# New slot tables for the three attention stages of a fused cross-attention / decoder-block kernel, and an earlier fetch of the kept context in the third

### What does this kernel compute?

```python
def _L0_xattn_ref(q, k, v, add_attn, mask, w_q, w_k, w_v, w_o, ln_g, ln_b):
    qh = (q @ w_q).reshape(B, L, 16, 64).transpose(0, 2, 1, 3)   # kh, vh alike
    attn = jnp.einsum('bhqd,bhkd->bhqk', qh * scale, kh) + add_attn
    attn = jnp.where(mask == 0, NEG_INF, attn)
    attn = jax.nn.softmax(attn, axis=-1)
    out = jnp.einsum('bhqk,bhkd->bhqd', attn, vh)
    out = out.transpose(0, 2, 1, 3).reshape(B, L, 16 * 64) @ w_o + residual
    return layernorm(out) * ln_g + ln_b

def _L1_xattn_ref(x, memory, mask, ...):
    x = _ln(x + _mha(x, x, sa_..., mask), ln1_g, ln1_b)
    x = _ln(x + _mha(x, memory, ca_..., None), ln2_g, ln2_b)
    h = jax.nn.relu(_linear(x, ff_w1, ff_b1))
    return _ln(x + _linear(h, ff_w2, ff_b2), ln3_g, ln3_b)

x = _L0_xattn_ref(x, ctx_1024, ctx_1024, side, key_mask, ...)
x = _L1_xattn_ref(x, ctx_1024, pair_mask, ...)
```

### What was edited?

Only the three tables change: slots of many steps move by a quarter of a slot to a few slots. C_TAKE goes from 12.5 to 16 slots ahead of its batch; it stays one fetch of 2 MB, and the last value projection that reads the context before it, V(1,1) of CA, goes from slots 44.5 to 47.5 to slots 35 to 38.5. No operation is added or removed. The core of the diff (what is not shown moves by similar steps):

```diff
 WIDE = {
-    "TILE": (1, 2, 3, 4),
-    "SENT": (1, 1.5, 2.5, 4.25),
-    "PV": (8.75, 8.75, 10.25, 10.25),
-    "R_COPY": 5.5,
-    "R_STORE": 6.5,
-    "SCALE": 11.5,
+    'TILE': (1, 2, 4.25, 3.5),
+    'SENT': (1, 2, 2.5, 4.75),
+    'PV': (10.75, 10.75, 10.75, 10.75),
+    'R_COPY': 6,
+    'R_STORE': 6.75,
+    'SCALE': 11,
...
-        ("V", 1, 0): ((4.5, 5, 6.5, 6.5), 7.5, 8.5),
+        ('V', 1, 0): ((4.5, 5, 7.5, 6.5), 7.5, 8),
...
-    "LOAD_RES": (41.5, 41.5, 43, 45),
+    'LOAD_RES': (37.5, 37.5, 39, 41),
...
 SECOND = {
-    "TILE": (1, 2, 3, 4),
-    "SENT": (1, 2, 3, 5.6),
-    "PV": (8, 8.5, 10, 10),
-    "R_LOAD": 9.5,
-    "SCALE": 11.5,
-    "GROUP_HI": (24.5, 13.5, 12, 13.5),
-    "GROUP_LO": (25, 13.5, 13.5, 13.5),
+    'TILE': (1, 2, 3.25, 4),
+    'SENT': (1, 2, 3.5, 5.6),
+    'PV': (8, 8, 10, 10),
+    'R_LOAD': 9,
+    'SCALE': 12,
+    'GROUP_HI': (22.5, 12.5, 12, 12.5),
+    'GROUP_LO': (24.5, 13, 13, 13),
...
 THIRD = {
-    "TILE": (1, 2.25, 3, 4),
-    "SENT": (1.25, 2, 3, 5.6),
-    "PV": (8.5, 8.5, 9, 10),
-    "R_LOAD": 9.5,
-    "SCALE": 11.5,
-    "STACK": ((-2.5, -2.5, -2), (-5, -5, -5)),
+    'TILE': (1, 2.25, 3, 4),
+    'SENT': (1.5, 2.25, 3.25, 5.85),
+    'PV': (8.75, 8.75, 10.25, 10.25),
+    'R_LOAD': 8.5,
+    'SCALE': 12,
+    'STACK': ((-2.5, -2.5, -2), (-4.5, -4.5, -4.5)),
...
-        ("V", 1, 1): ((44.5, 45.5, 46.5, 47), 47.5, 47.5),
+        ('V', 1, 1): ((35, 36, 37, 38), 38.5, 38.5),
...
-    "SQUARE": (79.5, 83.5, 95, 100),
+    'SQUARE': (81, 85, 96.5, 101),
...
-    "C_TAKE": -12.5,
+    'C_TAKE': -16,
 }
```

More of the change, by code:

```diff
@@ L185 @@
 WIDE = {
-    "TILE": (1, 2, 3, 4),
-    "SENT": (1, 1.5, 2.5, 4.25),
-    "PV": (8.75, 8.75, 10.25, 10.25),
-    "RECIP": 4.5,
-    "R_TURN": 5,
-    "R_COPY": 5.5,
-    "R_STORE": 6.5,
-    "R_LOAD": 8,
-    "SCALE": 11.5,
[L195 to L198, removed]
[12 rows of a table removed]
-    },
-    "OUT": ((41, 41.5, 41.5, 41.5), (42, 42, 42, 42), (43.5, 43.5, 43.5, 43.5), (47, 47, 48, 48)),
-    "X_HI": (-12.5, -12.5, -12, -11),
-    "X_LO": (-12, -12, -11, -9),
@@ L229 @@
-    "SIDE": (-1.5, 0, 1, 1.5),
-    "LOAD_MASK": -12,
-    "ROWMASK": -4.5,
+    'TILE': (1, 2, 4.25, 3.5),
+    'SENT': (1, 2, 2.5, 4.75),
+    'PV': (10.75, 10.75, 10.75, 10.75),
+    'R_TURN': 5,
+    'RECIP': 4.5,
+    'R_STORE': 6.75,
+    'R_LOAD': 8,
+    'SCALE': 11,
+    'GROUP_HI': 12.5,
+    'GROUP_LO': 12.5,
+    'STACK': ((-1.5, -1, -1), (-4.75, -3.25, -4.75)),
+    'JOB': {
[12 rows of a table added]
+    },
+    'OUT': ((41, 41.5, 41.5, 41.5), (42, 42, 42, 42), (43.5, 43.5, 43.5, 43.5), (47, 47, 48, 48)),
@@ new lines @@
+    'X_HI': (-12.5, -12.5, -12, -11),
+    'X_LO': (-12, -11.75, -11.25, -8.75),
+    'LOAD_X': (-20.5, -19, -18.5, -12.5),
+    'C_HI': (-11.5, -10.25, -8.25, -7.25),
+    'C_LO': (-10.5, -10, -8.5, -7),
+    'LOAD_C': (-19.5, -19, -11.7, -10),
+    'C_KEEP': (1.75, 2.75, 4.25, 4.75),
+    'LOAD_RES': (37.5, 37.5, 39, 41),
+    'RES': (40, 41, 42, 43),
+    'OUT_SUM': (42, 42.5, 44.5, 48.5),
+    'STATS': (42, 43.5, 46, 48.5),
+    'VAR': (42, 44.5, 49, 51.5),
+    'CENTRE': (42, 44.5, 46, 50.5),
@@ L232 @@
+    'NORM': (42.5, 46.5, 50.5, 52),
+    'STORE': (42, 47.5, 52, 53),
+    'LOAD_SIDE': (-3.5, -2, -1.5, -0.5),
+    'SIDE': (-1.5, -1.5, 0, 1.5),
+    'LOAD_MASK': -10.5,
+    'ROWMASK': -3.5,
+    'R_COPY': 6,
 }
 SECOND = {
-    "TILE": (1, 2, 3, 4),
-    "SENT": (1, 2, 3, 5.6),
-    "PV": (8, 8.5, 10, 10),
[L238 to L241, removed]
-    "R_LOAD": 9.5,
-    "SCALE": 11.5,
-    "GROUP_HI": (24.5, 13.5, 12, 13.5),
-    "GROUP_LO": (25, 13.5, 13.5, 13.5),
@@ L246 @@
-    "STACK": ((-2.5, -2.5, -2), (-5, -5, -5)),
-    "JOB": {
[12 rows of a table removed]
-    },
[L261 to L274, removed]
+    'TILE': (1, 2, 3.25, 4),
+    'SENT': (1, 2, 3.5, 5.6),
+    'PV': (8, 8, 10, 10),
+    'R_TURN': 5.5,
+    'RECIP': 5,
+    'R_STORE': 7,
+    'R_LOAD': 9,
+    'SCALE': 12,
+    'GROUP_HI': (22.5, 12.5, 12, 12.5),
+    'GROUP_LO': (24.5, 13, 13, 13),
+    'STACK': ((-2.5, -2.5, -2), (-5, -5, -5)),
+    'JOB': {
[12 rows of a table added]
+    },
+    'OUT': ((75.5, 76, 76.5, 77), (77.5, 79, 80, 81), (93, 93.5, 94.5, 95), (95.5, 97.5, 98, 98.5)),
@@ new lines @@
+    'X_TURN': (-16, -14, -13.5, -11.5),
+    'X_HI': (-15.25, -13.75, -13.25, -11.25),
+    'X_LO': (-14.5, -13, -12.5, -10.5),
+    'LOAD_X': (-31, -29.25, -27.25, -15.85),
+    'LOAD_RES': (41, 43, 48.5, 52),
+    'RES': (60, 63, 64.5, 71.5),
+    'OUT_SUM': (78.5, 82.5, 95.5, 99),
+    'SQUARE': (79.5, 83.5, 96.5, 100),
+    'VAR': (80.5, 84.5, 97.5, 101),
+    'CENTRE': (82.5, 86.5, 99.5, 103),
+    'GAIN': (83.5, 89.5, 101, 105.5),
+    'NORM': (84.5, 90, 101.5, 105),
+    'STORE': (85.5, 92, 103.5, 107),
@@ L275 @@
+    'R_COPY': 6,
 }
 THIRD = {
-    "TILE": (1, 2.25, 3, 4),
-    "SENT": (1.25, 2, 3, 5.6),
-    "PV": (8.5, 8.5, 9, 10),
[L282 to L285, removed]
-    "R_LOAD": 9.5,
-    "SCALE": 11.5,
[L288 to L291, removed]
[12 rows of a table removed]
-    },
-    "OUT": ((75.5, 76, 77, 78), (79, 80, 81, 82), (92.5, 93, 94, 94.5), (96, 96.5, 97.5, 98.5)),
-    "X_TURN": (-16, -13.5, -13, -11),
@@ new lines @@
+    'SENT': (1.5, 2.25, 3.25, 5.85),
+    'PV': (8.75, 8.75, 10.25, 10.25),
+    'R_TURN': 5.5,
+    'RECIP': 5,
+    'R_STORE': 6.5,
+    'R_LOAD': 8.5,
+    'SCALE': 12,
+    'GROUP_HI': (22.5, 13, 12, 13.5),
+    'GROUP_LO': (24.5, 14.5, 13.5, 13.5),
+    'STACK': ((-2.5, -2.5, -2), (-4.5, -4.5, -4.5)),
+    'JOB': {
[12 rows of a table added]
+    },
+    'OUT': ((75.5, 76, 77, 78), (79, 80, 81, 82), (92.5, 93, 93.5, 93.5), (94.5, 95.5, 97.5, 98)),
+    'X_TURN': (-15.5, -13, -12.5, -10.5),
+    'X_HI': (-15.25, -13.25, -12.75, -10.75),
@@ L320 @@
+    'X_LO': (-14.75, -13, -12.5, -10.5),
+    'LOAD_X': (-31.5, -29.5, -28, -16.1),
+    'LOAD_RES': (36, 38, 42, 45),
+    'RES': (60.5, 63, 64.5, 71.5),
+    'OUT_SUM': (78.5, 82.5, 95, 99),
+    'SQUARE': (81, 85, 96.5, 101),
+    'VAR': (80.5, 84.5, 97, 102.5),
+    'CENTRE': (83, 87, 99.5, 105),
+    'GAIN': (83.5, 89.5, 100.5, 105),
+    'NORM': (86, 90, 102.5, 106.5),
+    'STORE': (86, 91.5, 102.5, 106.5),
+    'C_TAKE': -16,
+    'R_COPY': 6,
 }
```

### Where does the old version spend its time?

One profiled execution on the slowest core, in us unless ns is written; L12 is line 12 of the kernel. 1 busy time (PEld: TensorE's weight loads), 2 busy tenths in 40 slices (PEclk: granted clock), 3 DMA queues, 4 the chain that ended last, 5 costly groups with the idle time before them and its releaser, 6 DMA issues.

```text
span 3905.8 us, 63149 instructions
## 1 busy us (share of the span) xinstructions
PE 3702.4 (95%) x20204; PEld 2737.4 (70%) x20204; DVE 2694.4 (69%) x5754; ACT 2191.7 (56%) x4852; POOL 1853.7 (47%) x1853
## 2 busy tenths in 40 slices
PE   8999999999999998999999998999999989999999
PEld 6666766666666665666676766666666658888887
DVE  6666656577776777888888887888888863444434
ACT  6555555555554546877778777777777752111111
POOL 5444444344443434766666655666666532112101
PEclk9999999999999999999999999999999999999999
DMA  6777767555555566766676657776666783122210
GB/s 197 205 200 220 218 196 217 153 152 147 149 141 145 145 191 183 184 180 175 177 186 182 153 157 199 185 181 175 166 169 177 197 215 95 60 61 77 66 30 33
DMA packets 893544, 618.99 MB, mean 158 GB/s; under 512 B 649504, under 2 KB 700192, under 8 KB 892192
## 3 DMA queue, kind: packets, MB, share of 16 engines
q1 hardware_dynamic: 879248, 573.00, 55.1%
q10 hardware_dynamic: 13968, 41.95, 3.2%
HBM read 222.84 MB, written 238.29 MB: 118 GB/s over the span
## 4 chain that ended last, share of the span: by engine, by line
PE 64%; DVE 11%; issue 7%; ACT 7%; DMA 5%; POOL 4%; SPq 2%; DVEq 0%; ACTq 0%; POOLq 0%
PE psV L1625 9%; PE psJ L1521 8%; PE psJ L1523 7%; PE psJ L1522 7%; PE psT L1597 6%; PE psS L1576 4%; POOL QS L2462 3%; PE psS L1522 3%; PE psS L1521 3%; PE psS L1523 3%; PE psS L1572 2%; ACT PR L1898 2%; PE psT L1521 2%; PE psT L1523 2%; PE psT L1522 2%
## 5 line engine op out<-in xcount | busy, mean ns | idle before, releaser
L2462 POOL TENSOR_SCALAR QS<-QK 32x1024 fp32r<-32x1024 f32 (+2 forms) x1152 | 1231.0, 1069 | 1071.5 <-DVE QK L2126 607.6
L1898 ACT ACTIVATE PR<-PR,MN 128x512 f32<-128x512 f32 x1536 | 1100.1, 717 | 670.3 <-DVE MN L2108 562.2
L2108 DVE CUSTOM_DVE_ANT_0 PR<-psS,RAW 128x512 f32<-128x512 f32 x1024 | 695.0, 683 | 455.2 <-PE psS L1573 368.4
L1597 PE MATMUL psT<-ID,PR 128*128 128x128 f32 x3912 | 598.5, 276 | 58.0 <-ACT PR L1898 56.6
L1597 PEld LDWEIGHTS psT<-ID,PR 128*128 128x128 f32 x3912 | 470.1, 141 | 212.9 <-ACT PR L1898 115.2
L1625 PE MATMUL psV<-plain 128*32 128x512 f32 (+1 forms) x3072 | 507.9, 610 | 22.6 <-DMA plain<-split_rows 10.7
L1576 PE MATMUL psS<-QS 128*128 128x512 f32 x1024 | 455.2, 446 | 39.3 <-DVE PR L2112 23.3
L2112 DVE TENSOR_SCALAR_CACHE_REDUCE PR<-psS 128x512 f32<-128x512 f32 x512 | 344.5, 682 | 90.3 <-PE psS L1576 87.4
L1945 ACT ACTIVATE PR<-psS,COLS 128x512 f32<-128x512 f32 x128 | 88.2, 689 | 560.3 <-PE psS L1523 560.3
L2204 DVE COPY plain<-psT 128x512 f32<-128x512 f32 x530 | 361.5, 682 | 0.9 <-PE psT L1597 0.9
L1923 ACT ACTIVATE plain<-psT 128x512 f32<-128x512 f32 x448 | 263.7, 589 | 139.5 <-PE psT L1597 137.2
(11 more groups left out here) (164 smaller groups left out, 8198.7 us busy)
## 6 DMA issues: line engine op xcount, KB each, us to landing
split_rows<-plain SPq DMA_DIRECT2D x366, 256.0 KB, 2.7
split_rows<-RAW SPq DMA_DIRECT2D x192, 256.0 KB, 2.7
x<-Y SPq DMA_DIRECT2D x96, 256.0 KB, 2.8
RAW<-x SPq DMA_DIRECT2D x96, 256.0 KB, 3.7
Y<-x SPq DMA_DIRECT2D x96, 256.0 KB, 3.7
kept_c<-R SPq DMA_DIRECT2D x32, 512.0 KB, 3.9
OG<-r_rows SPq DMA_DIRECT2D x128, 128.0 KB, 3.0
kept<-ROWS SPq DMA_DIRECT2D x32, 512.0 KB, 4.0
```

Of the source, the lines that this page charges most:

```text
L1597: mm = nc.tensor.transpose(dst[:, kt * P:(kt + 1) * P], prob(st, k)[:, kt * P:(kt + 1) * P], ID[:, :])
L1898: nc.scalar.activation(prob(st, k), prob(st, k), ACT.Exp, bias=MN[:, k % 8:k % 8 + 1], scale=-1.0, accum_out=row_sums(st, SM, g)[:, qt, j: ...
L2108: nc.vector.tensor_tensor_reduce(out=prob(st, k), in0=psS[:, n % 2], in1=FB[:, k % NT], scale=-st.scale, scalar=BIG, op0=ALU.add, op1=ALU. ...
L2462: nc.gpsimd.tensor_scalar(to, pair, 1.0, 1.0, ALU.mult, ALU.mult).then_inc(stacked, 1)
```

### How fast was the old version?

| what | value |
|---|---|
| time, median of 3 (lowest to highest) | 3911.04 us (3906.32 to 3917.04) |
| the profiled execution: its own time, its span | 3907.64 us, 3905.8 us |
| TensorE matmul busy | 3702.4 us, 95% |
| VectorE, ScalarE, GpSimd busy | 2694.4 us (69%), 2191.7 us (56%), 1853.7 us (47%) |
| granted TensorE clock, mean | 0.995 of full speed |
| TensorE busy in 750 to 900 us (L0b) | 143.96 of 150 us |
| TensorE busy in 1800 to 2000 us (SA) | 187.52 of 200 us |
| TensorE busy in 2800 to 3000 us (CA) | 187.48 of 200 us |
| ScalarE copy of a turned tile out of psT (P_HI) | 448 times, mean 589 ns |

### Faster or slower?

Change in run time: -2.9%.

The changed kernel takes 3795.4 us (median of 4 runs, 3787.25 to 3805.03), against 3912.69 us for the kernel before (4 runs): a ratio of 0.9705, 95% interval [0.968, 0.9729], so 117 us less.

A forecast was written before the change was run, and what follows sets the result against it. TensorE was taken to bound the kernel. Gains of 30 us (L0's reciprocal turn) and 14 us (SA and CA's turns), minus 4 us for new waits, made 40 us off: 3871 us, range 3845 to 3908.

The forecast's parts named there:

- the right sign: Whole kernel: forecast faster with chance 0.78, within 0.3% 0.13, slower 0.09.
- only the waits that it shows count: Whole kernel: TensorE busy 3702.4 of 3905.8 us, so reordering other engines gives back at most about 200 us.
- The turn of the reciprocals, forecast at 30 us off: L0a and L0b: VectorE's psT copy moved ahead of three operations takes two thirds off 45.3 us of waits.
- about 1.0 us of each wait was that queue: L0's reciprocal turn: 45.3 us over 45 waits, put down to VectorE's operations ahead of its psT copy.
- the later PV only for a danger: L0: PV two slots later helps fill the probability ring; part of the +32 us counter-case.
- SA and CA's turns, forecast at 14 us for both: SA and CA: a quarter of the 55.0 us that turns wait for EXP goes, 14 us.
- ScalarE's copies behind EXP: SA: ScalarE's 0.59 us copy comes behind EXP for 5 of 16 tiles; in CA the split does so.
- touch no wait of this size: Half-slot job moves, the earlier context fetch and V(1,1) were said to touch no wait as large as those counted.
- 4 us for new waits: Allowance of 4 us set against the gains for the half-slot moves, earlier context fetch and V(1,1).
- The strongest way to the other side: L0: later copies and PV fill rings, about 0.5 us more in each of 64 head groups, +32 us, 3943 us.

### Why the prediction had the right sign and less than half of the size

**The main cause of the outcome.** The kernel became 117 us faster (3912.69 to 3795.4 us, ratio 0.9705 [0.968, 0.9729]) because the new tables took away much of what delayed TensorE in two of the stages: 88.8 us in the two passes of the first attention (L0) and 36.1 us in the self attention (SA), by the traces. The second cross attention (CA, the third table) gave 14.4 us of it back in its first seven batches. The earlier context fetch did that: with it alone put back these batches took 738.0 us, 17.1 us less than in the kernel before. In L0 two things stand out. The turn of the reciprocals (a transpose on TensorE into a PSUM bank that VectorE must first have copied out) no longer stands behind VectorE's queue (60.7 to 9.9 us, 50.8 us). And PV (the product of the probabilities with the values) runs in one burst per head group instead of two, so that TensorE pays the way out of a burst half as often. With the PV row alone changed, the kernel took 3874.3 us, 26 us less, and the steps behind the bursts had gained 35 us before 13 us of new waits; in the changed kernel all steps other than that turn gained 38 us, largely the same steps. That the two sums answer to each other is read from the traces; no run had every row of the first table but PV. With VectorE's copy alone put back in the changed kernel, L0 took 32.8 us more; with PV's row alone in the kernel before, 21.8 us less. If these two are added, 34 of the 88.8 us remain; which rows they belong to stays open.

**That TensorE bounds the kernel and that only the waits that it shows count.** The first half was right: it is busy for 3657.0 of 3789.7 us now, and in 900 to 1200 us (L0b) it has no idle time left. The second half was wrong: idle time fell by 71 us, and busy time by another 45 us with the same matmuls. What matmuls lose behind one another, at the way out of a burst for example, is in no wait and could be won too.

**The turn of the reciprocals, forecast at 30 us off.** The place was right and the reasoning was wrong. The forecast took two thirds of 45.3 us because VectorE's copy out of that bank would come ahead of three other VectorE operations. With that one number alone changed, the turn gained 43 us and the kernel 7 us: VectorE had as much to do as before between two of its MAX operations on the scores, so the next score or projection waited instead, for VectorE's next results and for GpSimd's (those waits grew from 4.7 to 11.1 us). What was missing, as far as the runs show, was the room: with the projections, bias tiles and context split moved out of these slots as well, the stage gained 26.7 us instead of 7.0 (these moves shift the projections' matmuls too); and in the changed kernel, putting the number back costs 26 us by the medians (3821.3 us) and 29 us by the traces. That this lies near the 30 us of the forecast is luck, since the forecast did not count on the other rows. So the step "about 1.0 us of each wait was that queue" failed as a price for the reordering: moving an operation forward in a queue that is full up to the next consumer moves the wait. It also failed as a bound. The idle rows had 45.3 us; measured from start to start the turns took 60.7 us, of which 50.8 us went.

**PV.** The forecast took the later PV only for a danger. With its row alone the kernel gained 26 us, one of the two large gains of L0, and the forecast had no term for it, since the price of a burst is not in any wait: TensorE counts as busy there. It is seen in the step from the last PV matmul to the next one, 0.52 us against 0.23 us from a score to a turn.

**SA and CA's turns, forecast at 14 us for both.** Mis-sized. SA alone gained 36.1 us. The forecast's mechanism, ScalarE's copies behind EXP, is right for part of it: with those moves in SA, and the scaling and splitting of a head group's product moved ahead, SA gained 13.9 us and the kernel 6 us. The other 22 us needed the rest of the table, among it 12.5 us at the scores, for which the forecast had nothing; which rows of it did so stays open. CA's turns gained 9.5 us in its first seven batches.

**That the earlier context fetch, and the value projection moved ahead for it, touch no wait of this size; 4 us for new waits.** Wrong, and this step went against the sign. With the fetch put back by 3.5 slots the changed kernel takes 3765.3 us, 30 us less by the medians and 24 us by the traces; with the early fetch (and the projection that must precede it) alone, the kernel before takes 3964.5 us, 62 us more. The fetch goes out at slot 48 of a batch's 64, just when the last of the third head group's tiles that go through memory is read back for PV at slot 53. That read lands after 8.6 to 10.1 us instead of 3.2 to 4.3 us, and PV waits 3.5 to 5.7 us in each of the first seven batches. At 12.5 slots ahead the same fetch, again 2 MB, ran behind that read, and TensorE did not wait for it in these batches. The Trainium skill states in "DMA: Bandwidth & Descriptors", section "Issuing engines are not separate DMA queues", that transfers issued from ScalarE and from SyncE run on the same DMA engines and interleave. The trace agrees: the fetch is ScalarE's and the read SyncE's, and in one batch the read landed after 9.3 us instead of 3.3 us.

**The strongest way to the other side (later copies and a later PV fill their rings and make new waits in L0, 3943 us).** Its form was right in two of the partial changes (VectorE's copy moved alone gave 36 us back, PV moved alone 13 us), but not for the table as a whole, which has almost none of these waits.

**The range, 3845 to 3908 us.** It was built around 40 us and left no place for a gain larger than the waits that had been looked at. The terms were too small: 30 us were forecast for L0, where 88.8 us went, and 14 us for SA and CA's turns, where SA alone gave 36.1 us; CA lost 14.4 us where 4 us had been set for all new waits. The trace of before had more to give: 203 us of idle TensorE in all, and besides them the time that counts as busy.

### What carries over to other kernels?

When a timetable is changed, price a wait by what its whole queue has to do until the next consumer: pulling one operation ahead in a full queue won 7 us of the 43 us of its wait, and with room made in the same slots as well the stage won 27 us. Look for the price of changing between kinds of work on the bounding engine, by the time from start to start, since no idle row shows it (26 us for halving PV's bursts). Find out which small read with a deadline a large early transfer meets, though another engine issues it: here the read took 9.3 us to land instead of 3.3, and 3.5 slots decided over 24 to 30 us.

### What did the runs show of the hardware that had not been expected?

- A 2 MB fetch in flight lengthened a small transposed read from 3.3 to 9.3 us, although it had been issued from another engine. With the early fetch in the kernel before, one batch had a read of 21.3 us, and there the fetch itself took 22.1 us.
- TensorE waited 5.18 us until 2610 us, and from 2608 to 2616 us the granted clock was 0.57 and 0.58 on average, near the lower of its two levels (1.2 GHz). The mean clock of CA's six middle batches was 0.97 in the changed kernel and 1.00 in the kernel before; with the fetch late three of these batches kept 1.00 and the other three 0.98.
- In L0a and L0b the first matmul after a burst of PV matmuls started 522 to 523 ns after the last of them in every case, whether it was a score or a projection's product (126 bursts in the kernel before, 63 in the changed one).
